# Filling TensorE's waits in the preparation of an AdaLN block with products that nobody reads

## The chip, the cores and the metric

The kernel runs on one core of one Trainium2 chip. The metric is the device time of one execution in microseconds, the median of three runs. The core has five engines with queues of their own: TensorE (PE), VectorE (DVE), ScalarE (ACT), GpSimd (POOL) and SyncE (SP), which here only issues DMAs. They wait for one another by semaphores.

## What is computed

One transformer block with adaptive layer norms, for x of 2 x 1024 tokens of 128 float32 values:

```python
mod = (_silu(L0_c) @ L0_wmod).reshape(2, 6, 1, -1)
sa, ca, ga, sb, cb, gb = (mod[:, i] for i in range(6))
ga = (2 * (ga >= 0) - 1) * jnp.maximum(jnp.abs(ga), 0.25)   # gb alike
h = _layernorm(x) * (1 + ca) + sa
x = x + ga * attention(h)     # 16 heads of 8, k and q layer-normed per head, causal, softmax, Wo, bo
h = _layernorm(x) * (1 + cb) + sb
x = x + gb * experts(h)       # 8 experts, one for each token, 256 places each, 128 -> 512 -> 128
```

## The kernel before, in words

Tokens are held in 16 tiles of 128, eight for each batch row (b = 0, 1). Each engine has one program, written out by hand in its order, so a wait holds up all that stands behind it on that engine.

**Preparation.** TensorE first transposes the small inputs (L1254 to L1257, after the small loads and GpSimd's constants), then multiplies the modulation weights by silu(c) (L1264, L1265). VectorE copies the small transposes out, makes the statistics of x (L759, L764), silu's last steps (L794 to L796), half of the normalised tiles (L801), the modulation columns (L805 to L808) and the centred weights wqk (L810 to L817). ScalarE makes the other half of the tiles (L615). TensorE transposes all eight tiles (L1268, L1273), ScalarE applies the modulation on the way out of PSUM to hT (L634), and TensorE projects q and k together (`project_qk`, L1280, eight products of 256 columns, in float32) and v (`project_v`, L1287). ScalarE squares the q and k (L642, into the two buffers of sq), VectorE sums the squares by head (L834), ScalarE takes roots (L650), VectorE inverts them (L841) and scales (L844) to qkn. In ScalarE's order the standard deviations of the other batch's tiles (`token_std(2)`, L607) stand ahead of the squares, and they wait for VectorE's moments (L764). TensorE transposes qkn (L1292), ScalarE scales it (L685), and it is split in three bf16 parts: the first and the residue by VectorE (L859, L862), the second by ScalarE (L668), the third by GpSimd (L548). Between these, ScalarE normalises the tiles of batch 1 (L615), and TensorE transposes them (L1317). Then batch 1 goes through L634, L1280, L1287, L642, L834 and so on in the same way. VectorE works out between the two, after its last residue, a bound on the scores (L867 to L889, with one root on ScalarE, L696) and copies silu(c) to full width (L893), before the sums of batch 1.

**Copies into the stack.** The parts are placed row by row in the tile stack, in four groups of heads (quads). SyncE issues ten copies for each quad of batch 0 (L392), 40 in all, after semaphore q_r has counted four residues (L862); GpSimd issues the eight of the third parts.

**Main loop.** 144 units of four blocks of scores: TensorE multiplies (`scores`, L1397), ScalarE exponentiates (L711), GpSimd masks on the diagonal (L570), TensorE multiplies by the values (`values`, L1429). Units 0 to 9 are round 0, units 10 to 35 begin with round 1. In each of the first two rounds of a batch, units 0 and 5 wait for a quad of the stack:

```python
                if r % BATCH < 2 and u % 5 == 0:
                    stack_there(pe, b, 2 * (r % BATCH) + u // 5)
```

Scores run four units ahead of the values. The router's steps, output projections and the second batch's split stand at fixed units among them. The sixteen units of the experts come last (L1509 to L1577), and their results, in four buffers of the tile ye (L1220, L1221), are added to the output by GpSimd (L593).

**Names that the change touches.** psS are three PSUM tiles of two banks (psS[0] gets the projections of the first half, L1280), psM is one bank. sq is the tile of the squares, 128 x 2 x 512 float32, read last by L834 for batch 1. Each of the four places in TensorE's program: its start (before L1252), after the small transposes (L1259), after `project_v` of batch 0 (before the loop of L1292), and after the wait for q_n 4, before the projections of batch 1.

Of the kernel before, what the change touches and what calls it, by code (L numbers as in the profile page):

```python
# [6 lines left out]
BF16 = mybir.dt.bfloat16  # L7
# [6 lines left out]
P = 128  # L14
# [16 lines left out]
def adaln_block(nc, x, Wk, Wq, Wv, Wo, bo, kln_w, kln_b, qln_w, qln_b,  # L31
                router_w, w1, b1, w2, b2, c, wmod, out):
    B, T, D = x.shape
# [69 lines left out]
    def masked(n):  # L103

        return any(j == i for _, j, i in BLOCKS[n])

    def runs(blocks, joins):

        found = []
        for k in range(len(blocks)):  # L110
# [16 lines left out]
          (118, 3, "turn"), (120, 3, "project"), (122, 2, "counts"), (124, 3, "rstd"), (126, 3, "centre"),  # L127
          (127, 3, "modulate"), (128, 3, "turn_h"), (130, 3, "logits"), (138, 3, "counts")]
    ORDER = [(stage, step) for _, stage, step in AT if step not in ("rstd", "centre")] + [(STAGES - 1, step) for step in STEPS]
    ON_PE = [step for step in ORDER if step[1] != "modulate"]  # L130
    SIDE = {1: ("rows", 0), 8: ("bias", 0), 10: ("parts", 0), 14: ("parts", 1), 20: ("parts", 2), 24: ("parts", 3),
# [25 lines left out]
    NY = 4  # L157
# [7 lines left out]
    with ExitStack() as ctx:  # L165
        def sb(name, shape, dt=F32):
            return ctx.enter_context(nc.sbuf_tensor(name, shape, dt))

        def ps(name, shape):
            return ctx.enter_context(nc.psum_tensor(name, shape, F32))  # L170

        def sem(name):
            return ctx.enter_context(nc.semaphore(name))


        psS = [ps(f"psS{i}", [P, 2, 512]) for i in range(NPS)]
        psV = ps("psV", [P, 512])
        psM = ps("psM", [P, 512])
# [12 lines left out]
        zeros = sb("zeros", [P, XW * SPE])  # L191
        epsc = sb("epsc", [P, 1])
        warm = sb("warm", [P, 1])

        xt = sb("xt", [P, TT, D])
        wst = sb("wst", [P, 2, D])
# [35 lines left out]
        sq = sb("sq", [P, 2, 512])  # L232
# [46 lines left out]
        xeT = sb("xeT", [P, 2, P])  # L279
        hid = qkn[:, :, :, :].rearrange("p t a d -> p (t a d)")[:, 0:2 * FC * P].rearrange(  # L280
            "p (b f c) -> p b f c", b=2, f=FC)
        ye = sb("ye", [P, NY, D])
        yw = gsign[:, :, :, :].rearrange("p b i d -> p (b i) d")
        b2b = xn

# [8 lines left out]

        k_pool = sem("k_pool")
        k_sp = sem("k_sp")
        c_T = sem("c_T")
        c_cp = sem("c_cp")
        c_exp = sem("c_exp")
# [207 lines left out]
        def _(pool):  # L507
# [54 lines left out]
            def mask_units():  # L562
                sent = 0
                for n in range(TOTAL):
                    if masked(n):
                        pool.wait_ge(s_exp, n + 1)
                        for k, (_, j, i) in enumerate(BLOCKS[n]):
                            if j == i:
                                v = pbuf[n % NPB][:, :, P * k:P * k + P]
                                ins = nc.gpsimd.affine_select(  # L570
                                    out=v, in_=v, compare_op=ALU.is_ge, fill=0.0, base=0,
                                    pattern=[[0, 2], [1, P]], channel_multiplier=-1)
                        ins.then_inc(s_mask, 1)
                    if n in SCATTERS:
                        if sent == 0:
                            pool.wait_ge(z_d, 16 * 2 * E)
                        for t in range(sent, sent + SCATTERS[n]):
                            scatter(t)
                        sent += SCATTERS[n]
                return sent  # L580
# [156 lines left out]
        def _(dve):  # L737
            chain = [0]
            V = nc.vector
# [41 lines left out]
                                       op0=ALU.mult, op1=ALU.mult).then_inc(n_f, 1)  # L781


            V.memset(epsc[:, :], EPS).then_inc(c_ep, 1)
            V.memset(psV[:, :], 0.0)
            V.memset(stack[0][:, 0, :, :].rearrange("p h t -> p (h t)").bitcast(F32), 0.0).then_inc(k_st[0], 1)
# [462 lines left out]
        @block.tensor  # L1249
        def _(pe):  # L1250
            T_ = nc.tensor
            pe.wait_ge(k_pool, K_POOL)  # L1252
            pe.wait_ge(l_small, 96)
            T_.transpose(psM[:, 0:B], crow[:, :], ident[0:B, 0:B])  # L1254
            T_.transpose(psM[0:HD, 4:8], lnr[:, :], ident[0:4, 0:4])
            for f in range(FC):
                ins = T_.transpose(psM[:, 32 + E * f:32 + E * f + E],  # L1257
                                   b1r[:, P * f:P * f + P], ident[0:E, 0:E])
            ins.then_inc(c_T, 1)  # L1259
            pe.wait_ge(c_silu, 1)  # L1260
            pe.wait_ge(c_cp, 2)
            pe.wait_ge(l_wm, 16)
            for a in range(2):
                T_.matmul(psM[:, 64 + B * a:64 + B * a + B], wm[:, D * a:D * a + D], sT[:, :], start=True, stop=True)  # L1264
            T_.matmul(psM[:, 72:76], e8[:, :], lnT[:, :], start=True, stop=True).then_inc(c_mod, 1)  # L1265
            pe.wait_ge(n_xn, 1)
            for t in range(4):
                ins = T_.transpose(psN[:, P * t:P * t + P], xn[:, t, :], ident[:, :])  # L1268
            ins.then_inc(n_T, 1)
# [6 lines left out]
            def project_qk(dst, t0):  # L1276

                for t in range(2):
                    at = (t0 + t) * P
                    ins = T_.matmul(dst[:, 256 * t:256 * t + 256], hT[:, at:at + P],  # L1280
                                    wqk[:, :, :].rearrange("p a d -> p (a d)"), start=True, stop=True)
                return ins

            def project_v(dst, t0):
                for t in range(4):
                    at = (t0 + t) * P
                    ins = T_.matmul(dst[:, P * t:P * t + P], hT[:, at:at + P], wv[:, :], start=True, stop=True)  # L1287
                return ins

            def transpose_qk(dst, half, a):  # L1290
                for t in range(4):
                    ins = T_.transpose(dst[:, P * t:P * t + P], qkn[:, 4 * half + t, a, :], ident[:, :])  # L1292
                return ins
# [6 lines left out]
                    project_qk(psS[n // 2][:, n % 2, :], 2 * n).then_inc(q_mm, 1)  # L1300
            for half in range(2):
                project_v(psO[half], 4 * half).then_inc(v_mm, 1)
            for n in range(4):
                half, a = divmod(n, 2)
                pe.wait_ge(q_n, 2 * half + 2)
                if n < 2:
                    pe.wait_ge(n_h, n + 1)
                else:
                    pe.wait_ge(q_f, n - 1)
                transpose_qk((psN, psM)[n % 2], half, a).then_inc(q_T, 1)  # L1310


            for half in range(2):
# [3 lines left out]
                    ins = T_.transpose(psO[half][:, P * t:P * t + P], xn[:, 4 * half + t, :], ident[:, :])  # L1317
                ins.then_inc(n_T, 1)
            pe.wait_ge(q_n, 4)
            for half in range(2):  # L1320
                pe.wait_ge(n_h, 3 + half)
                for n in range(2 * half, 2 * half + 2):
                    project_qk(psS[n // 2][:, n % 2, :], 2 * n).then_inc(q_mm, 1)
# [290 lines left out]
```

## Time and profile before

| what | value |
|---|---|
| median of 3 runs | 252.88 us (252.79 to 253.08) |
| the profiled execution, its own time | 252.25 us |
| its span, first to last instruction | 250.4 us |
| TensorE busy | 201.8 us (81%) |
| ScalarE busy | 180.8 us (72%) |
| VectorE busy | 147.7 us (59%) |
| GpSimd busy | 113.5 us (45%) |
| mean granted clock of TensorE | 0.919 |

The profile is of one execution. Busy times are of the page's first part; the times of rows are microseconds from the span's start. The granted clock is 1.00 at 2.4 GHz and 0.50 at 1.2 GHz; the mean over a stretch lies between where the clock changed within it. A float32 product shows as two records.

### The profile page before, as it was taken

Reading aid. Unit: us, or ns where it says so; the run is one execution under the profiler, and the core shown is the slowest. Engines: PE = TensorE matmul, PEld = TensorE weight load, DVE = VectorE, ACT = ScalarE, POOL = GpSimd, SP = SyncE. Lnnn points to the kernel's source line nnn. Section 1 sums busy time; section 2 is a strip of 40 time slices with the busy share of each in tenths; the row PEclk is TensorE's granted clock in tenths of the full one; section 3 lists DMA queues with packets and bytes.
Section 4 is the critical chain, followed back from the end, with each engine's and each line's share of the span. In section 5 each row is a group of like instructions: output and inputs, shape, how many; then the busy total and the mean of one; then the engine's idle time right before and its main releaser. Section 6 shows DMA issues by size and latency. Waiting matters only on the chain.

```text
span 250.4 us, 7303 instructions
## 1 busy us (share of the span) xinstructions
PE 201.8 (81%) x2789; PEld 135.2 (54%) x2789; DVE 147.7 (59%) x533; ACT 180.8 (72%) x257; POOL 113.5 (45%) x192
## 2 busy tenths in 40 slices
PE   0397569495888999999599999999989739989970
PEld 0376556142443444443146657757757528989960
DVE  6878798752386569420012885655472466889960
ACT  2458856977489899999789898899999723434420
POOL 8600364357140505045546562373344210768783
PEclk9999558679799999999979999999999975999997
DMA  5400017343776034344422232234231052253342
GB/s 153 133 1 0 0 44 182 98 98 93 194 171 230 27 96 103 95 103 107 109 65 65 65 109 65 64 113 125 57 108 38 3 131 83 36 108 35 31 36 20
DMA packets 24925, 21.26 MB, mean 85 GB/s; under 512 B 3486, under 2 KB 20399, under 8 KB 24884
## 3 DMA queue, kind: packets, MB, share of 16 engines
q1 hardware_dynamic: 21812, 18.17, 27.3%
q0 software_dynamic: 3072, 2.54, 6.6%
q8 instruction: 26, 0.43, 0.8%
q14 instruction: 15, 0.12, 0.2%
HBM read 8.13 MB, written 5.34 MB: 54 GB/s over the span
## 4 chain that ended last, share of the span: by engine, by line
PE 56%; DVE 17%; ACT 12%; issue 7%; DMA 4%; POOL 1%; SPq 1%; POOLq 1%; ACTq 0%; DVEq 0%
PE psV L1429 21%; PE psS L1397 11%; ACT pbuf L711 8%; PE psS L1280 5%; PE psS L1522 5%; PE psM L1577 2%; PE psM L1463 2%; PE psM L1468 2%; PE psM L1473 2%; PE psS L1577 2%; PE psM L1443 2%; DMA dispatched_last<-h,slot 1%; DMA stack<-dispatched_last 1%; ACT xn L615 1%; DMA b1r<-in_L_ffn_b 1%
## 5 line engine op out<-in xcount | busy, mean ns | idle before, releaser
L711 ACT ACTIVATE pbuf<-psS 128x1024 f32<-128x1024 f32 x144 | 135.7, 1057 | 16.2 <-PE psS L1397 10.3
L570 POOL TENSOR_SCALAR_AFFINE_SELECT pbuf<-pbuf 128x256 f32<-128x256 f32 x128 | 53.7, 440 | 84.2 <-ACT pbuf L711 83.2
L1429 PE MATMUL psV<-pbuf,vz 128*18 128x128 f32 (+1 forms) x1760 | 79.3, 315 | 1.0 <-DVE ots L1000 1.0
L1429 PEld LDWEIGHTS psV<-pbuf,vz 128*18 128x18 f32 x1760 | 45.7, 99 | 26.4 <-issue 17.5
L1397 PE MATMUL psS<-stack 64*128 64x256 bf16 (+3 forms) x480 | 48.9, 305 | 11.9 <-issue 6.4
L1397 PEld LDWEIGHTS psS<-stack 64*128 64x128 bf16 x480 | 17.4, 95 | 38.2 <-ACT pbuf L711 17.5
L593 POOL DMA_INDIRECT out<-ye,back x16 | 25.0, 1565 | 7.1 <-issue 4.2
L731 ACT ACTIVATE qkn<-psS,b1c 128x128 f32<-128x128 f32 x32 | 10.0, 363 | 17.6 <-PE psS L1522 17.4
L1000 DVE COPY ots<-psV 128x512 f32<-128x512 f32 x8 | 5.5, 689 | 25.0 <-PE psV L1429 25.0
L1522 PE MATMUL psS<-xeT,stack 128*128 128x128 f32 x128 | 19.0, 296 | 0.7 <-DVE xeT L1153 0.7
L556 POOL DMA_INDIRECT dispatched<-h,slot x14 | 13.8, 984 | 9.3 <-DVE slot L1123 5.7
L1522 PEld LDWEIGHTS psS<-xeT,stack 128*128 128x128 f32 x128 | 17.3, 210 | 1.1 <-DVE xeT L1153 1.1
L1280 PE MATMUL psS<-wqk,hT 128*128 128x256 f32 x32 | 11.9, 553 | 3.0 <-ACT hT L634 3.0
L548 POOL TENSOR_TENSOR parts<-res,parts 128x512 bf16<-128x512 f32 x4 | 5.1, 1287 | 19.6 <-ACT parts L668 19.6
L1280 PEld LDWEIGHTS psS<-wqk,hT 128*128 128x128 f32 x32 | 9.2, 294 | 5.7 <-issue 3.7
L1058 DVE COPY attnT<-psM 128x512 f32<-128x512 f32 (+1 forms) x10 | 5.8, 584 | 10.6 <-PE psM L1463 10.6
L1240 DVE TENSOR_SCALAR qkn<-psS,b1c 128x128 f32<-128x128 f32 x32 | 9.7, 344 | 1.1 <-PE psS L1522 0.2
L1577 PE MATMUL psS<-stack,qkn 128*128 128x128 f32 x64 | 9.0, 285 | 0.3 <-issue 0.3
L904 DVE TENSOR_SCALAR qkf<-psM,lncol 128x512 f32<-128x512 f32 x4 | 3.2, 810 | 9.0 <-PE psM L1292 9.0
L1577 PEld LDWEIGHTS psS<-stack,qkn 128*128 128x128 f32 x64 | 8.2, 201 | 0.6 <-ACT qkn L731 0.6
L1577 PE MATMUL psM<-stack,qkn 128*128 128x128 f32 x64 | 8.5, 276 | 0.0
L1577 PEld LDWEIGHTS psM<-stack,qkn 128*128 128x128 f32 x64 | 7.8, 192 | 0.0
(205 smaller groups left out, 270.0 us busy)
## 6 DMA issues: line engine op xcount, KB each, us to landing
stack<-parts SPq DMA_DIRECT2D x88, 64.0 KB, 2.1
stack<-in_L_ffn_w SPq DMA_DIRECT2D x32, 128.0 KB
dispatched<-zeros SPq DMA_DIRECT2D x8, 132.0 KB, 2.0
dispatched_last<-zeros SPq DMA_DIRECT2D x8, 132.0 KB, 1.9
xe<-dispatched SPq DMA_DIRECT2D x4, 264.0 KB, 4.0
xt<-in_L_attn_x SPq DMA_DIRECT2D x2, 512.0 KB, 3.8
stack<-spare SPq DMA_DIRECT2D x4, 256.0 KB, 6.1
out<-xt SPq DMA_DIRECT2D x3, 256.0 KB, 2.5
```

Of the source, the lines that this page charges most:

```text
L556: nc.gpsimd.indirect_dma_start(out=(xl_dram if stage == STAGES - 1 else xs_dram)[:, :], out_offset=bass.IndirectOffsetOnAxis(ap=slot[:, t: ...
L570: ins = nc.gpsimd.affine_select(out=v, in_=v, compare_op=ALU.is_ge, fill=0.0, base=0, pattern=[[0, 2], [1, P]], channel_multiplier=-1)
L593: nc.gpsimd.indirect_dma_start(out=out_rows, out_offset=bass.IndirectOffsetOnAxis(ap=back[:, half, e:e + 1], axis=0), in_=ye[:, n % NY, :] ...
L711: nc.scalar.activation(pbuf[n % NPB][:, :, :], psS[n % NPS][:, :, :], ACT.Exp).then_inc(s_exp, 1)
L731: ins = nc.scalar.activation(hid[:, n % 2, f, :], psS[n % 2][:, 0, P * f:P * f + P], ACT.Relu, bias=b1c[:, f, e:e + 1])
L1058: V.tensor_copy(attnT[:, P * h0:P * h0 + w], psM[:, 0:w]).then_inc(t_v, 1)
L1240: ins = V.tensor_scalar(hid[:, n % 2, f, :], psS[n % 2][:, 1, P * (f - 2):P * (f - 1)], b1c[:, f, e:e + 1], 0.0, ALU.add, ALU.max)
L1280: ins = T_.matmul(dst[:, 256 * t:256 * t + 256], hT[:, at:at + P], wqk[:, :, :].rearrange("p a d -> p (a d)"), start=True, stop=True)
L1397: ins = T_.matmul(psS[n % NPS][:, g, P * k:P * k + w], stack[b][rows, 1, p, j * P:j * P + P], stack[b][rows, 0, p, i * P:i * P + w], start ...
L1429: ins = T_.matmul(psV[r0:r0 + 2 * VW, c[0] * P:(c[0] + len(c)) * P], vz[:, b * NT + j, p // 4, p % 2 * 2 + g, z:z + 2 * VW], src[:, at[0]: ...
L1522: ins = T_.matmul(psS[n % 2][:, f // 2, P * (f % 2):P * (f % 2) + P], w1s[:, e, P * f:P * f + P], xeT[:, n % 2, :], start=True, stop=True)
L1577: ins = T_.matmul((psN, psM)[n % 2][:, 0:D], hid[:, n % 2, f, :], w2s[:, e, D * f:D * f + D], start=(f == 0), stop=(f == FC - 1))
```

## The change

A bf16 tile warmth of 128 x 512 is set to 1.0 by VectorE's first instruction. TensorE multiplies it by its own first 128 columns 9 times at its start, 12 times after the small transposes, 8 times after the first batch's projections and 10 times before those of the second, each into a PSUM bank that is overwritten before it is next read. The tile ye is no longer allocated: it is the first half of sq.

```diff
--- before.py
+++ after.py
@@ -191,6 +191,7 @@
         zeros = sb("zeros", [P, XW * SPE])
         epsc = sb("epsc", [P, 1])
         warm = sb("warm", [P, 1])
+        warmth = sb("warmth", [P, 512], BF16)
 
         xt = sb("xt", [P, TT, D])
         wst = sb("wst", [P, 2, D])
@@ -279,7 +280,7 @@
         xeT = sb("xeT", [P, 2, P])
         hid = qkn[:, :, :, :].rearrange("p t a d -> p (t a d)")[:, 0:2 * FC * P].rearrange(
             "p (b f c) -> p b f c", b=2, f=FC)
-        ye = sb("ye", [P, NY, D])
+        ye = sq[:, 0, :].rearrange("p (y d) -> p y d", y=NY)
         yw = gsign[:, :, :, :].rearrange("p b i d -> p (b i) d")
         b2b = xn
 
@@ -294,6 +295,7 @@
 
         k_pool = sem("k_pool")
         k_sp = sem("k_sp")
+        k_w = sem("k_w")
         c_T = sem("c_T")
         c_cp = sem("c_cp")
         c_exp = sem("c_exp")
@@ -781,6 +783,7 @@
                                        op0=ALU.mult, op1=ALU.mult).then_inc(n_f, 1)
 
 
+            V.memset(warmth[:, :], 1.0).then_inc(k_w, 1)
             V.memset(epsc[:, :], EPS).then_inc(c_ep, 1)
             V.memset(psV[:, :], 0.0)
             V.memset(stack[0][:, 0, :, :].rearrange("p h t -> p (h t)").bitcast(F32), 0.0).then_inc(k_st[0], 1)
@@ -1249,6 +1252,14 @@
         @block.tensor
         def _(pe):
             T_ = nc.tensor
+
+            def keep_warm(count, dst):
+
+                for _ in range(count):
+                    T_.matmul(dst, warmth[:, 0:P], warmth[:, :], start=True, stop=True)
+
+            pe.wait_ge(k_w, 1)
+            keep_warm(9, psS[0][:, 0, :])
             pe.wait_ge(k_pool, K_POOL)
             pe.wait_ge(l_small, 96)
             T_.transpose(psM[:, 0:B], crow[:, :], ident[0:B, 0:B])
@@ -1257,6 +1268,7 @@
                 ins = T_.transpose(psM[:, 32 + E * f:32 + E * f + E],
                                    b1r[:, P * f:P * f + P], ident[0:E, 0:E])
             ins.then_inc(c_T, 1)
+            keep_warm(12, psS[0][:, 0, :])
             pe.wait_ge(c_silu, 1)
             pe.wait_ge(c_cp, 2)
             pe.wait_ge(l_wm, 16)
@@ -1300,6 +1312,7 @@
                     project_qk(psS[n // 2][:, n % 2, :], 2 * n).then_inc(q_mm, 1)
             for half in range(2):
                 project_v(psO[half], 4 * half).then_inc(v_mm, 1)
+            keep_warm(8, psM[:, :])
             for n in range(4):
                 half, a = divmod(n, 2)
                 pe.wait_ge(q_n, 2 * half + 2)
@@ -1317,6 +1330,7 @@
                     ins = T_.transpose(psO[half][:, P * t:P * t + P], xn[:, 4 * half + t, :], ident[:, :])
                 ins.then_inc(n_T, 1)
             pe.wait_ge(q_n, 4)
+            keep_warm(10, psS[0][:, 0, :])
             for half in range(2):
                 pe.wait_ge(n_h, 3 + half)
                 for n in range(2 * half, 2 * half + 2):
```

## Rows read from the trace of the kernel before

**Rows 1.** The page's slices of the span: granted clock in tenths, 40 slices of 6.26 us.

```profile
PEclk9999558679799999999979999999999975999997
```

**Rows 2.** L1280 on PE by stretches: us, busy (records), clock, DMA share, GB/s.

```profile
14.94:18.64 3.70, 3.70 (x9) 1.00 0.01 2
18.64:20.29 1.65, 1.65 (x9) 1.00 0.00 0
...
33.65:39.12 5.47, 5.47 (x13) 0.50 0.45 99
```

**Rows 3.** Timeline of PE: start, us, line, operation, records, idle before and releaser.

```profile
6.28 0.57 PE L1257 MATMUL psM<-ident,b1r 8*128 8x8 f32 x4
10.45 1.02 PE L1264 MATMUL psM<-sT,wm 128*128 128x2 f32 x4 [3.59 <-DVE sT L796]
...
12.79 1.11 PE L1268 MATMUL psS<-ident,xn 128*128 128x128 f32 x4 [0.82 <-DVE xn L801]
...
21.18 1.06 PE L1287 MATMUL psS<-wv,hT 128*128 128x128 f32 x8
24.05 0.66 PE L1292 MATMUL psS<-ident,qkn 128*128 128x128 f32 x4 [1.80 <-DVE qkn L844]
...
27.21 1.09 PE L1292 MATMUL psS<-ident,qkn 128*128 128x128 f32 x4 [2.06 <-ACT qkf L685]
...
29.79 1.06 PE L1317 MATMUL psS<-ident,xn 128*128 128x128 f32 x4
33.65 6.39 PE L1280 MATMUL psS<-wqk,hT 128*128 128x256 f32 x16 [2.79 <-ACT hT L634]
...
42.52 1.02 PE L1330 MATMUL psS<-wm,silub 128*128 128x512 f32 x2
...
103.58 0.60 PE L1397 MATMUL psS<-stack 64*128 64x512 bf16 x4
```

**Rows 4.** Timeline of PE from 58 us.

```profile
63.29 0.61 PE L1397 MATMUL psS<-stack 64*128 64x512 bf16 x2 [3.75 <-issue]
```

**Rows 5.** L711 (exponentials) on ACT by stretches, columns as in rows 2.

```profile
0.00:61.30 61.30, 14.38 (x15) 0.83 0.31 80
```

**Rows 6.** Timeline of SP from 30 us.

```profile
33.32 28.43 SPq L392 DMA_DIRECT2D stack<-parts  x40
```

**Rows 7.** DMA issues from 30 to 70 us: count, KB each, median us to landing.

```profile
stack<-parts SPq DMA_DIRECT2D x40, 64.0 KB, 2.5
```

**Rows 8.** Timeline of DVE.

```profile
1.05 0.48 DVE L785 MEMSET psV<- 128x512 f32 x1
...
12.66 0.15 DVE L805 COPY modc<-psM 128x2 f32<-128x2 f32 x1
...
13.83 0.36 DVE L817 COPY wqk<-wcen 128x128 f32<-128x128 f32 x2
...
21.12 0.69 DVE L834 TENSOR_REDUCE var<-sq 128x64 f32<-128x512 f32 x1 [0.18 <-ACT sq L642]
...
32.54 0.69 DVE L862 TENSOR_TENSOR res<-qkf,parts 128x512 f32<-128x512 f32 x1
...
37.30 0.34 DVE L893 COPY silub<-sT 128x128 f32<-128x128 f32 x2
38.20 1.28 DVE L834 TENSOR_REDUCE var<-sq 128x64 f32<-128x512 f32 x2 [0.56 <-ACT sq L642]
...
40.70 0.69 DVE L834 TENSOR_REDUCE var<-sq 128x64 f32<-128x512 f32 x1 [0.25 <-ACT sq L642]
```

**Rows 9.** Timeline of ACT from 12 us.

```profile
14.01 0.78 ACT L634 ACTIVATE hT<-psS,modc 128x512 f32<-128x512 f32 x1 [0.62 <-PE psS L1268]
...
16.45 0.30 ACT L607 ACTIVATE nw<-mv,epsc 128x8 f32<-128x8 f32 x1 [0.88 <-DVE mv L764]
...
28.28 0.63 ACT L668 ACTIVATE parts<-res 128x512 bf16<-128x512 f32 x1 [0.55 <-DVE res L862]
28.82 0.76 ACT L685 ACTIVATE qkf<-psS,lncol 128x512 f32<-128x512 f32 x1
```

## The prediction

> **What bounds the kernel now.** I first read the busy slices: TensorE is the busiest engine, but the change sits in the first 45 us, where its digits are low and its granted clock sinks to half [rows 1]. The two levels are 2.4 GHz (1.00) and 1.2 GHz (0.50). Next come the stretches of the two weight projections, L1280. The first has 9 records in the 3.70 us from 14.94 and 9 in the 1.65 us from 18.64 (records that straddle count twice); the second has 13 records in 5.47 us at 0.50 [rows 2]. So up to 18.64 the first one really ran at the lower level: the 1.00 printed there is only what stands before the first recorded change of clock. The transposes agree: four at 12.79 take 1.11 us, like the four at 27.21 (1.09 us, clock 0.50), while four at 24.05 take 0.66 us [rows 3]. The clock fell at 25.5, after an idle stretch from 22.24 to 24.05 and eight short transposes.
>
> What does the preparation deliver, and who waits for it last? The page lists the main loop's first stall: TensorE starts unit 15 at 63.29 after 3.75 us of idling that no engine's semaphore explains [rows 4]. Exactly 15 exponentials had run by 61.3 [rows 5], and unit 15 is unit 5 of its round, one that waits for the copies of the fourth quad (`stack_there`). SyncE issues the 40 copies of batch 0 back to back from 33.32 to 61.75, 0.71 us each [rows 6]; the last issue begins near 61.15, and a copy lands 2.5 us after its issue by the median of these 40 [rows 7], so at about 63.3 to 63.7. That is the start of unit 15. **The end of the preparation is thus the start of SyncE's queue at 33.3 plus 30 us**, and not the start of the main loop at 44 to 46. SyncE starts when the fourth residue is made (VectorE L862, 32.54 to 33.23) [rows 8].
>
> **The change part by part.**
>
> One multiply, 512 columns in bf16. The nearest row is L1397 at full clock with bf16 and 512 columns: four in pairs, so two steps, in 0.60 us; the run-out of a group is 0.16 us (L1287 begins 21.18, ends 22.24, while eight records take 0.89 by their spacing), which leaves 0.22 us a step [rows 3]. Upper bound: a float32 record of L1330, two of them in 1.02 us with their run-out, 0.43 us each [rows 3]. I take 0.22 at full and 0.43 at half clock, by the bf16 row.
>
> The memset of warmth on VectorE: 512 values, like psV's 0.48 us [rows 8], at 0.9 us. VectorE's memsets end 0.5 us later (about 6.35), and it then waits for TensorE's first transposes, which end at 6.85 [rows 3]. Hidden; without that cover it would cost its 0.48 us.
>
> Nine multiplies. They start at about 1.4 and take 3.9 us at half clock: done by 5.3, before the small transposes, whose last four start at 6.28 [rows 3] behind two others of about 0.1 us. Cost zero; at the upper price (0.86 at half clock, 7.7 us) they would end at 9.1 and hold everything up, which the bf16 row makes unlikely. They may raise the clock.
>
> Twelve multiplies from 6.9. At full clock 2.6 us: done at 9.5, before the silu ends and L1264 starts at 10.45. At half clock 5.2 us: done at 12.0, and L1264 and L1265 (now 10.45 to 11.98) would end at 13.5 instead. VectorE waits for them at 12.66 and has then 1.53 us to the end of wqk at 14.19 [rows 8], so wqk would be ready near 15.0, where L1280 now starts at 14.94 [rows 2]: 0.1 us.
>
> What a full clock at 12.79 would give (case A). The first four transposes save 0.45 us: hT (L634) starts at 13.55 instead of 14.01 [rows 9], L1280 at 14.45, after wqk at 14.19. Its eight multiplies, two records each, take 0.43 us each at full clock (half of 0.85, from 13 records in 5.47 us), 3.4 us in all, and the last is at 17.9 instead of 20.4. But the squares on ScalarE stand behind L607 (16.45 to 16.75) [rows 9], which waits for VectorE's moments and not for TensorE. So the first square starts at 16.77, the first sum at 17.39, and four sums at the spacing of L834 x2 (1.28 us a pair [rows 8]) end near 20.0, where now the fourth ends at 21.81 [rows 8]. **Of 2.5 us, 1.8 us pass on**, to SyncE's start, the gate and the end.
>
> Does it hold? After the twelve, TensorE is idle from 9.5 to 10.45, does six small products of 2 and 4 columns in under 1 us, and is idle again until 12.79. That resembles the stretch 22.24 to 25.5, idle 1.8 us and then eight transposes, at whose end the clock fell. I take it that the clock is back at half before 12.79, and that L1280 runs as now. **Term: 0 us.** The bounds are 0 and -1.8. The Trainium skill speaks for the other end: "TensorE: Matmul & The Clock Gate", in its section on why this matters, advises only against long idle gaps between bursts, and none here is long, so by it the clock would stay up and the time would be that of case A. The fall at 25.5 after gaps of about 2 us is what I hold against it.
>
> Eight multiplies from 22.24. The clock is full there, 1.7 us, ending at 24.0; the transposes wait until 24.05 anyway. Clock full beyond 25.5: the transposes at 27.21 then take 0.4 us less, but their reader L685 starts at 28.82 behind L668 (28.28 to 28.91) [rows 9], which waits for VectorE; now the four are done near 28.3. Worth nothing.
>
> Ten multiplies after the transposes of L1317 end at 30.85 [rows 3] (29.3 at full clock). With these 4.3 us (half) TensorE is busy throughout and the clock rises while they run, so they are done at 33 to 35.1; the second L1280 starts at 33.65 or up to 1.5 us later. At full clock it takes 3.4 us (plus at most 0.5 for the second hT, ready at 34.7) instead of 6.4: 2.5 us earlier in the usual case. **What is late next:** VectorE is busy until 37.98 with the bound on the scores and silub (L893) [rows 8], in order ahead of the sums. So the sums run from 38.0, and with each square waiting for a buffer end at 40.6 instead of 41.39 [rows 8]: 0.75 us of 2.5. And all of that is before unit 0; the gate at 63.29 does not move. Units 0 to 14 merely finish 0.75 us earlier and TensorE idles 4.5 us instead of 3.75. **Term: 0 us.** For the same reason 1.5 us of delay would vanish in the gap.
>
> ye in sq's place: sq is last read at 41.39, ye first written in the last stage; same sizes, same instructions. Cost zero.
>
> Sum: 0 for the forecast. The profiled execution took 252.25 us (span 250.4 and 1.85 around it), 0.6 under the median; the terms are differences and are set against 252.88.
>
> **The rivals.**
>
> A, the clock holds to the first projection: 252.88 - 1.8 = 251.1. For it: no idle gap left in 0 to 15 us exceeds 1.7 us, and the clock may be raised twice. Against: the fall at 25.5. A partial form (the rise comes earlier than 18.64) gives part of it, and a shifted loop meets later falls of the clock differently.
>
> B, the gate is not the copies but something that follows the loop: then the 0.75 us of the second set pass through, 252.1 alone, and 250.3 with A. For it: the wait is named only "issue". Against: unit number and landing time coincide.
>
> C, slower: the eight multiplies meet a half clock. They then end at 25.7 instead of 24.0, the transposes of L1292 begin 1.6 us late, the second qkf (26.95 now) comes 0.7 late, and the chain through L668 and L862 to SyncE's start moves by 0.5 to 0.7 us: 253.5. It decides if the clock is at 0.50 at 22.24. Against: 7.3 us of dense multiplication precede it, and now the clock is full there.
>
> D, the multiplies do not move the clock at all, because a product of ones counts for nothing: 252.9; it has the time of the forecast, and is within its chance.
>
> **How the numbers follow.** Differences of about 0.2% (0.5 us) are what a measurement of this kernel can tell from none. Forecast (with D) 0.52; A, whole or in part, over 0.5 us, 0.28; B, also with A, 0.10; C and small mishaps 0.10. Predicted is the likeliest case, 252.8 (0.1 for partial gains). The range goes from A with 0.2 of luck, 250.9, to near C, 253.3; beyond it lie A with B, and C's upper part. Within the likeliest case alone: 252.5 to 253.1. Faster: A and B, 0.38; same 0.52; slower 0.10.
>
> **What the changed profile would show.** Right: the nine and twelve end before 6.1 and 10.4; transposes at 12.8 still take 1.1 us for four; the second L1280 takes about 4 us; VectorE's last sum ends near 40.6; SyncE starts its 40 copies near 33.3 and unit 15 starts near 63.3, after a longer idling of TensorE. Wrong: SyncE's start near 31.5 with four transposes at 12.8 in 0.66 us (A); unit 15 well before 30 us after SyncE's start (B); L1292 starting near 25.7 (C).

## The result, and the profile after

The changed kernel takes 249.89 us (median of 4 runs, 248.46 to 250.73) against 252.88; the ratio is 0.9875 with an interval of 0.9827 to 0.9923. The profiled execution took 250.26 us, its span is 248.4 us. Three microseconds were gained where none were forecast. The ratios in this document leave out executions more than 1.5% above a kernel's fastest; means are of all executions.

TensorE's timeline of the changed kernel (start, length, line, idle before; L1259 is the helper that does the multiplies nobody reads):

```profile
1.53 4.02 PE L1259 MATMUL psS<-warmth 128*128 128x512 bf16 x9 [1.53 <-DVE warmth L786]
...
5.72 0.57 PE L1268 MATMUL psM<-ident,b1r 8*128 8x8 f32 x4
6.23 3.22 PE L1259 MATMUL psS<-warmth 128*128 128x512 bf16 x12
...
11.32 0.66 PE L1280 MATMUL psS<-ident,xn 128*128 128x128 f32 x4 [1.22 <-DVE xn L804]
...
13.00 3.69 PE L1292 MATMUL psS<-wqk,hT 128*128 128x256 f32 x16 [0.38 <-ACT hT L636]
...
27.14 2.59 PE L1259 MATMUL psS<-warmth 128*128 128x512 bf16 x10
30.23 3.72 PE L1292 MATMUL psS<-wqk,hT 128*128 128x256 f32 x16 [0.50 <-ACT hT L636]
...
59.18 0.61 PE L1411 MATMUL psS<-stack 64*128 64x512 bf16 x2 [3.48 <-issue]
```

The nine and the twelve fit where they were expected to, the nine at 0.45 us each, so at half clock; the twelve took 3.22 us, between the 2.8 of a full and the 4.4 of a half clock in other traces below, so the clock rose while they ran. But the four transposes of x (L1280 here, L1268 before) start 1.47 us earlier and take 0.66 us instead of 1.11, and the first projection (L1292, before L1280) 3.69 us: the clock held. Unit 15 starts at 59.18, 4.11 us earlier than in [rows 4]. SyncE's timeline and VectorE's say what came before it:

```profile
30.00 27.64 SPq L394 DMA_DIRECT2D stack<-parts  x40
```

```profile
8.23 0.22 DVE L797 TENSOR_SCALAR silu<-silu 128x2 f32<-128x2 f32 x1
...
15.79 2.69 DVE L837 TENSOR_REDUCE var<-sq 128x64 f32<-128x512 f32 x4
...
34.95 2.69 DVE L837 TENSOR_REDUCE var<-sq 128x64 f32<-128x512 f32 x4 [0.62 <-issue]
```

SyncE starts its 40 copies at 30.00 instead of 33.32 [rows 6]: 1.47 us because the transposes start earlier, and 1.85 us from there on, which is case A of the prediction (its four sums run back to back from 15.79 to 18.48, as worked out there). The 1.47 us are not the clock's. VectorE's first silu step, on 128 x 2 values, took 1.18 us from 8.79 in the profile before and 0.22 from 8.23 here, so it ended 1.52 us earlier, 0.56 by its start and 0.96 by its length. Rows of VectorE and of GpSimd in the kernel before, which the prediction had not looked at:

```profile
8.79 1.18 DVE L794 TENSOR_SCALAR silu<-silu 128x2 f32<-128x2 f32 x1
10.00 0.17 DVE L795 RECIPROCAL silu<-silu 128x2 f32<-128x2 f32 x1
```

```profile
8.76 0.28 POOL L534 TENSOR_SCALAR_AFFINE_SELECT upper<-onesb 128x128 bf16<-128x128 bf16 x1
9.00 0.94 POOL L536 MEMSET mask<- 128x1024 f32 x1
```

The long step ends just when GpSimd's memset of the mask does (9.94). The Trainium skill, "SBUF — State Buffer", section "Who interferes with whom", says that a tensor_scalar of VectorE can, in its two-port modes, take the pair of SBUF ports that it shares with GpSimd, and that whoever comes second is blocked for the whole of the other's instruction. The ends in the rows fit it; the order does not show, as the step is recorded from 8.79, before the memset's start at 9.00.

Of the 4.11 us of lead at unit 15, 2.0 are left at the end. The stretches of TensorE's clock (length, busy, records, clock) show where it goes:

```profile
24.50:27.50 3.00, 3.00 (x14) 0.50 0.02 5
30.23:33.79 3.56, 3.56 (x17) 1.00 0.31 74
...
59.00:65.00 6.00, 5.82 (x50) 0.50 0.92 201
120.00:126.50 6.50, 5.73 (x61) 0.50 0.13 42
```

From its start unit 15 meets a half clock for 6 us, where it was 3.1 us before, and near 120 us the half clock lasts 6.8 us instead of 3.4. From unit 15 to the copy of round 1's sums 0.47 us are given back, from round 2's to round 3's 1.33, and 0.3 after round 7's.

### The profile page after: what moved, and what is told of

Read it like the earlier page. It is cut to its first block, busy times and chain, and to the rows that moved or that the text cites. A ratio compares the mean times of both kernels' runs of the same rounds, so it can differ in the third digit from the quotient of the medians.

```text
span 248.4 us, 7380 instructions
## 1 busy us (share of the span) xinstructions
PE 211.4 (85%) x2827; PEld 136.1 (55%) x2828; DVE 146.5 (59%) x534; ACT 180.3 (73%) x257; POOL 113.0 (45%) x192
## 4 chain that ended last, share of the span: by engine, by line
PE 60%; DVE 17%; ACT 12%; issue 7%; POOLq 1%; POOL 1%; ACTq 0%; DVEq 0%
PE psV L1443 22%; PE psS L1411 11%; ACT pbuf L713 9%; PE psS L1536 7%; PE psS L1591 3%; PE psM L1591 3%; PE psM L1477 2%; PE psM L1482 2%; DVE bst L761 2%; PE psM L1487 2%; PE psM L1457 2%; PE psS L1292 1%; DVE stack L789 1%; ACT xn L617 1%; PE psM L1304 1%
## 5 line engine op out<-in xcount | busy, mean ns | idle before, releaser
L1443 PEld LDWEIGHTS psV<-pbuf,vz 128*18 128x18 f32 x1760 | 46.1, 100 | 26.3 <-issue 17.4
L1411 PE MATMUL psS<-stack 64*128 64x256 bf16 (+3 forms) x480 | 50.0, 306 | 9.3 <-issue 6.4
L595 POOL DMA_INDIRECT out<-sq,back x16 | 24.9, 1556 | 6.7 <-issue 3.0
L1003 DVE COPY ots<-psV 128x512 f32<-128x512 f32 x8 | 5.5, 689 | 26.3 <-PE psV L1443 26.3
L1259 PE MATMUL psS<-warmth 128*128 128x512 bf16 x31 | 9.8, 480 | 1.5 <-DVE warmth L786 1.5
L1292 PE MATMUL psS<-wqk,hT 128*128 128x256 f32 x32 | 7.4, 385 | 0.9 <-ACT hT L636 0.9
```

The costliest lines, as they stand in the source:

```text
L595: nc.gpsimd.indirect_dma_start(out=out_rows, out_offset=bass.IndirectOffsetOnAxis(ap=back[:, half, e:e + 1], axis=0), in_=ye[:, n % NY, :] ...
L1259: T_.matmul(dst, warmth[:, 0:P], warmth[:, :], start=True, stop=True)
L1411: ins = T_.matmul(psS[n % NPS][:, g, P * k:P * k + w], stack[b][rows, 1, p, j * P:j * P + P], stack[b][rows, 0, p, i * P:i * P + w], start ...
L1443: ins = T_.matmul(psV[r0:r0 + 2 * VW, c[0] * P:(c[0] + len(c)) * P], vz[:, b * NT + j, p // 4, p % 2 * 2 + g, z:z + 2 * VW], src[:, at[0]: ...
```

## The experiments

Means and medians are of device times in us, each beside the kernel before on the same chip. The first three groups ran on one chip, the last two on another.

**Each place for itself.** Four kernels from the changed one, with calls of keep_warm left out (p12 keeps 9 and 12, p34 keeps 8 and 10):

```diff
-            keep_warm(9, psS[0][:, 0, :])     # out in p34, p2
-            keep_warm(12, psS[0][:, 0, :])    # out in p34, p1
-            keep_warm(8, psM[:, :])           # out in p12, p1, p2
-            keep_warm(10, psS[0][:, 0, :])    # out in p12, p1, p2
```

> Only the 9 and the 12 multiplies (places one and two), none in places three and four. Theory, now that the changed kernel's trace is known: the whole gain is made in the first projection chain, before SyncE's 40 copies start, so this kernel has nearly all of it: SyncE's start near 30.0 instead of 33.3, unit 15 near 59.5 to 60, median 249.5 to 250.8. The rival, that the multiplies of places three and four carry the gain (the second projection ends 6 us earlier in the changed kernel), expects 252 to 253.

> Only the 8 and the 10 multiplies (places three and four). Theory: the second projection runs at full clock (about 3.7 us instead of 6.4), but SyncE's start stays at 33.3 and unit 15 at 63.3; median 252.5 to 253.1. Rival (the gate is not SyncE's copies): 252.1 or less, 250.1 if the full 2.7 us pass. It also has the memset and TensorE's wait for it, without multiplies at the start: if the small transposes still start at 6.15, the memset has no part in their being 0.55 us earlier.

> Only the 9 multiplies at the start. They raise the clock once, near 5 to 7 us, and nothing holds it afterwards. Theory: the first transposes of x and the projection run at half clock again, at least in part; what remains is the earlier start of the small transposes (5.6 instead of 6.15) with the escape of VectorE's L797 from GpSimd's memset (1.18 us before, 0.22 in the changed kernel), worth 1.5 us together: 251.4. If the earlier start is chance of the loads: 252.9.

> Only the 12 multiplies after the small transposes. They start at half clock, run for up to 5.2 us and delay the modulation products by up to 1.5 us, but raise the clock before the first transposes of x. Theory: first projection at full clock, squares behind VectorE's moments: a gain of 1.0 to 1.8 us, 251.1 to 251.9; SyncE's start 31.5 to 32.3. Rival (the clock's help needs both places): 252.9 or slower.

| kernel | median (range, runs) | ratio to before | SyncE's start | unit 15 |
|---|---|---|---|---|
| before | 252.96 (252.0 to 254.84, 11) | | 33.32 | 63.29 |
| p12 | 251.05 (248.57 to 253.22, 6) | 0.9888 (0.9841 to 0.9936) | 33.61 | 63.42 |
| p34 | 249.29 (248.55 to 253.88, 7) | 0.9822 (0.9785 to 0.9859) | 32.89 | 62.50 |
| p1 | 249.90 (247.87 to 251.1, 6) | 0.9836 (0.9791 to 0.9881) | 33.18 | 63.89 |
| p2 | 249.33 (246.78 to 252.16, 6) | 0.9828 (0.9780 to 0.9877) | 30.54 | 60.22 |

(The two columns at the right are of the one profiled execution; for before, of the profile shown ahead of the prediction.) The theory that the first chain has the whole gain fell here: every subset gains, even nine multiplies at the start, with SyncE's start where it was. (p12's one trace had the long silu step, 1.83 us, and the clock fell before the projection.) In p34 the second projection took 3.72 us and unit 15 still came 29.6 us after SyncE's start, so its gain did not pass there either. What p1, p2 and p34 had in common lay in the main loop: from the copy of round 2's sums to that of round 3's they took 26.3, 26.1 and 26.6 us, before 28.1 and p12 28.8.

**What is left without the clock.** Traces of the same kernels again, the multiplies shrunk (pad39), and all of them taken out (none, which also drops TensorE's wait for k_w):

```diff
-                    T_.matmul(dst, warmth[:, 0:P], warmth[:, :], start=True, stop=True)
+                    T_.matmul(dst[0:8, 0:4], warmth[:, 0:8], warmth[:, 0:4], start=True, stop=True)
```

> The kernel before once more, for a second trace of it. Theory (its slow parts belong to the program): silu's first step (VectorE L794) again takes 1.2 to 1.8 us beside GpSimd's memsets, the second fall of the clock with the 2.7 us stall of TensorE stands again near 121 to 124 us, SyncE's start near 33.3. Rival (chance of each execution): one of the three differs by more than 0.5 us.

> The changed kernel once more, with its spread. Theory: its time hangs on where the falls of the clock meet the work, so its runs spread over 2 us or more, around 250; the stall of 2.7 us near 118 to 121 stands again, since it belongs to the place of the instructions in TensorE's program.

> The changed kernel with each of the 39 multiplies shrunk to 8 x 4 results of 8 columns: the same number of instructions in the same places, but next to no work. Theory one (the gain comes from the clock): 252.5 to 253.5, as before. Theory two (part of it comes from the added instructions, which move the later ones against the fetches of TensorE's program): faster than before by 1 us or more, and the changed kernel is faster than this one only by what the earlier chain saves, 0 to 2 us.

> No multiply and no wait for warmth: what is left of the change is VectorE's memset and the results in the squares' buffer. Theory: TensorE's program is that of before, so the stall near 121 to 124 us is back at 2.7 us and the time is that of before, 252.5 to 253.5. Rival (the memset's shift of VectorE or the buffer carry the gain that all four partial kernels had in common): 250 to 251.5.

before_again took 248.56 us in its one execution, and its trace shows chance: the small loads landed 0.56 us earlier, silu's first step started at 8.22, and it slipped past GpSimd. SyncE started at 30.97. Rows of VectorE and of TensorE:

```profile
8.22 0.22 DVE L794 TENSOR_SCALAR silu<-silu 128x2 f32<-128x2 f32 x1
```

```profile
5.59 0.23 PE L1254 MATMUL psM<-ident,crow 2*128 2x2 f32 x1 [5.59 <-DMA b1r<-in_L_ffn_b]
...
11.31 1.12 PE L1268 MATMUL psS<-ident,xn 128*128 128x128 f32 x4 [0.89 <-DVE xn L801]
```

The transposes start at 11.31, as in the changed kernel's profile, with no multiply before them. So 1.47 us of the profile's lead can come to either kernel: of the 17 traces without an added wait for silu, the step took 0.21 to 0.31 us in five and 1.18 to 1.83 in twelve. after_again had a median of 249.13 (6 runs), pad39 251.75 (12 runs; ratio 0.9978, 0.9935 to 1.0020), none 252.66 (12 runs; 1.0037, 0.9992 to 1.0082). The memset and the shared buffer bring nothing, as forecast; the 39 instructions without their work little; and the stall of 2.67 us stood again in the changed kernel as expected, 3.03 us long (near 118 to 121).

In after_again the clock did not hold. TensorE by stretch, and its timeline:

```profile
12.20:15.00 2.80, 2.80 (x9) 0.50 0.01 3
```

```profile
5.68 0.39 PE L1268 MATMUL psM<-ident,b1r 8*128 8x8 f32 x4
6.00 2.77 PE L1259 MATMUL psS<-warmth 128*128 128x512 bf16 x12
...
11.31 0.71 PE L1280 MATMUL psS<-ident,xn 128*128 128x128 f32 x4 [1.50 <-DVE xn L804]
11.99 1.09 PE L1285 MATMUL psM<-ident,xn 128*128 128x128 f32 x4
13.05 4.75 PE L1292 MATMUL psS<-wqk,hT 128*128 128x256 f32 x16
```

It fell near 11.8, after the idle gap from 9.8 to 11.3, as the prediction had it, and the projection took 4.75 us. Of the eight traces here with full multiplies at both first places, the clock fell near 12 in five and held in three. The rows tell the two kinds apart well before 12. In the five that fell (after_again, p12, m12, silu_after, v17g) the last small transposes took 0.39 us, so the clock was full after the nine, and twelve multiplies took 2.8 us (v17g's eight 1.9). In the three that held (after, after_third, gate_after) the small transposes took 0.57 us, and the twelve 3.2 to 4.4, so the clock rose only while they ran. p2, which has the twelve alone, is of the second kind: 4.81 us for them, then four transposes in 0.66. So an early rise went with a fall near 12 and a late one with a clock that held, in nine traces of nine; no experiment shows that the one makes the other.

**The same instructions, half of them full.** m12 has the 9 and 12 full and the rest shrunk, m34 the reverse; gate_before moves the last quad's ten copies; pad9 has nine shrunk multiplies and no other.

```diff
             # m12: pad(8, ...), pad(10, ...); m34: pad(9, ...), pad(12, ...); pad9: pad(9, ...) alone
             # gate_before: SyncE
-            for quad in range(1, QUADS):
+            for quad in range(1, QUADS - 1):
             # and GpSimd, behind its eight
+            pool.wait_ge(q_r, 4)
+            for part in range(2):
+                stack_part(pool, 0, QUADS - 1, part, st_d[0][QUADS - 1])
```

> All 39 instructions in their places, so that TensorE's later program lies as in the changed kernel, but only the 9 and the 12 are full multiplies, the 8 and the 10 are shrunk. Theory (the clock's help is made in the first projection chain): most of the gain of the changed kernel over the shrunk one, so 249.5 to 250.7 where before has 252 to 252.9. Rival (any place helps alike): half of it or less.

> The reverse of m12: only the 8 and the 10 are full multiplies. Theory: the second projection runs at full clock but SyncE's start and unit 15 do not move, so the time of the shrunk kernel and of before, within 0.5 us. If the 1.8% gain of the kernel with these two places alone was the second projection, this one has it too: 248.5 to 250. If that was the place of the instructions, it does not.

> The kernel before with the ten copies of the last quad of batch 0 issued by GpSimd after its own eight, instead of by SyncE as the last of 40. Theory (unit 15 waits for those copies): the idling of TensorE before unit 15 (3.75 us) goes or shrinks below 1 us, SyncE is done 7 us earlier, and 2 to 3.5 us are gained. Rival (the wait is something else): unit 15 still starts near 63.3 and the time is that of before.

> Nine shrunk multiplies at the start and no other, so no help for the clock, but 18 more instructions in TensorE's program. Theory (the three kernels with 9, 12 and 18 added multiplies gained 2 us behind unit 46 because their later instructions lie otherwise against the fetches of the program): the stretch between the copies of rounds 2 and 3 takes 26.1 to 26.7 us instead of 28.1 to 29.4, the clock does not fall near 121 us, and the time is 249.8 to 251 where before has 252 to 252.9. Rival (those gains were the clock's): the time of before.

| kernel | median (runs) | mean | ratio to before |
|---|---|---|---|
| before | 253.17 (29) | 252.86 | |
| m12 | 251.09 (12) | 250.82 | 0.9945 (0.9888 to 1.0003) |
| m34 | 250.67 (12) | 250.53 | 0.9944 (0.9901 to 0.9986) |
| gate_before | 248.15 (6) | 248.27 | 0.9882 (0.9816 to 0.9947) |
| pad9 | 249.89 (12) | 249.74 | 0.9921 (0.9871 to 0.9970) |

**pad9** gains 3.1 us in the mean with no help for the clock, as much as the change itself. Its timeline of TensorE, then the kernel before's:

```profile
122.83 0.61 PE L1413 MATMUL psS<-stack 64*128 64x512 bf16 x6 [0.82 <-ACT pbuf L713]
...
126.15 0.38 PE L1413 MATMUL psS<-stack 64*128 64x384 bf16 x3 [1.24 <-issue]
```

```profile
124.08 0.71 PE L1397 MATMUL psS<-stack 64*128 64x512 bf16 x6 [2.67 <-issue]
```

The stall that no engine explains is 1.24 us instead of 2.67, the clock does not fall after it, and VectorE's copies of rounds 2 and 3 show the stretch:

```profile
101.35 0.69 DVE L1003 COPY ots<-psV 128x512 f32<-128x512 f32 x1 [0.81 <-PE psV L1445]
...
127.59 0.69 DVE L1003 COPY ots<-psV 128x512 f32<-128x512 f32 x1 [14.66 <-PE psV L1445]
```

26.24 us, where before took 28.06: 1.8 of the 3.1 us. TensorE's program branches there over the second `maxima`. The stall goes with a fetch of the program. The DMA queues show packets of a queue named instruction; here are the two that count (packets, MB, share of the 16 engines), before's between 121.3 and 121.5, then pad9's between 123.7 and 123.9:

```profile
q8 instruction: 1, 0.02, 36.5%
```

```profile
q8 instruction: 1, 0.02, 28.5%
```

In all 20 traces such a packet starts 2.3 to 2.9 us before TensorE goes on after this stall. Where the stall is long (2.5 to 3.0 us, 14 traces) it starts within 0.7 us of the stall's beginning; where it is short (six traces) it starts 0.85 to 1.3 us ahead of it, while TensorE still works (p12, of the short kind, has a second gap of 1.1 us just before). Why it starts earlier with some numbers of added instructions, and that the branch sets it off, is argued from the place, not shown. With 9, 12, 17 (v17g, below) and 18 added multiplies the stretch was short, with 0, 21 and 39 long; so the 39 of the change do not gain here.

**gate_before** gains 4.6 us in the mean. SyncE's queue and TensorE's around unit 15:

```profile
32.27 22.11 SPq L392 DMA_DIRECT2D stack<-parts  x30
```

```profile
59.00 0.66 PE L1400 MATMUL psS<-stack 64*128 64x256 bf16 x6
59.98 1.06 PE L1432 MATMUL psV<-pbuf,vz 128*18 128x256 f32 x20 [0.32 <-DVE ots L1003]
```

The six records at 59.00 are unit 14's four and unit 15's first two, the latter from 59.27: the 3.75 us of idling are gone. The gain is above the 2 to 3.5 us expected; with the idling gone, the half clock that before had at unit 15 (63.0 to 66.4) is gone too, and the clock is full from 54.1 to 118.9. Unit 15 did wait for the last of SyncE's 40 copies; in all 17 traces with 40 of them it starts 28.8 to 30.7 us after the first. Case B of the prediction is out. m12 and m34 lie 0.7 and 1.0 us under pad39's mean of 251.55 (below), with standard errors of 0.6 and 0.4. m12's median is 0.4 us above the theory's range, and in its trace the clock fell near 12 and SyncE started at 33.40. For m34 0.5 was the most expected, and its trace (SyncE's start 32.80, unit 15 at 62.27) shows no way by which the second projection's 2.6 us reach the end: this part stays open.

**With the collision taken out, and the gate moved in both.** silu_after and silu_pad39 are the changed kernel and pad39 with one more wait; gate_after is the changed kernel with gate_before's edit; v17g has 9 and 8 multiplies at the first two places only, the wait and the moved copies.

```diff
             pool.wait_ge(k_pool, K_POOL)
+            pool.wait_ge(c_silu, 1)
```

> The changed kernel, with GpSimd waiting for silu before its memset of the mask, so that VectorE's silu steps never stand beside it. Theory: VectorE's L797 takes 0.2 to 0.3 us in every execution, the first transposes of x start near 11.3, and 0.7 to 1.5 us are gained over the changed kernel's median: 248 to 249.3. Rival (the collision only moves elsewhere): 249 to 250.

> The same with the 39 multiplies shrunk. Theory (the clock gives 1.0 to 1.9 us in the first projection chain and nothing in the second): 1.0 to 2 us slower than silu_after. Rival (the clock's part is larger, the second projection counts too): over 2.5 us slower. Rival (the clock gives nothing): within 0.5 us.

> The changed kernel with the last quad's ten copies issued by GpSimd, as in gate_before. Theory: with the wait before unit 15 gone, the start of the main loop counts, so the second projection's help (up to 0.8 us by VectorE's chain) adds to the first's: 2.5 to 4 us faster than gate_before, if the rest were equal: 244.5 to 246. Rival (only the first chain counts): 246 to 247.

> Nine and eight multiplies at the first two places only (34 more instructions, in the range in which the later program lay well), GpSimd's wait for silu, and the last quad's copies on GpSimd. Theory: first chain at full clock 1 to 1.8, silu 1.5 (in most executions), copies 3.5, place of the instructions 2: 243.5 to 246. Rival (they overlap): 246 to 247.5.

| kernel | median (runs) | mean | ratio to before |
|---|---|---|---|
| before | 252.55 (23) | 252.47 | |
| silu_after | 249.76 (12) | 249.34 | 0.9859 (0.9812 to 0.9905) |
| silu_pad39 | 248.89 (12) | 249.35 | 0.9850 (0.9812 to 0.9888) |
| gate_after | 245.76 (6) | 245.76 | 0.9674 (0.9607 to 0.9741) |
| v17g | 245.23 (6) | 245.17 | 0.9724 (0.9675 to 0.9773) |

The wait makes silu's first step 0.31 and 0.19 us in the two traces, and pad39 2.2 us faster than its mean in the other sets of runs; but then full and shrunk multiplies do not differ (0.0 us, standard error 0.7), as the second rival had it. In silu_after the clock had fallen at 12.1 and the projection took 4.97 us; in silu_pad39, without help, 4.44; SyncE started at 30.79 and 30.69. gate_after is 2.5 us faster than gate_before by means, and 2.1 if each is taken against before on its own chip (6.7 and 4.6), with a standard error of 1: with the wait for copies out of the way the change is worth about what it is worth with it. That is too wide to say whether more than the first chain's 1.8 counts. v17g and gate_after are the fastest kernels of the study, 7 us under before; the moved copies carry most of it.

**The pair once more.** The changed kernel and pad39 side by side:

> The changed kernel, beside pad39 on the same chip. Theory (the clock's help in the first chain is 0 to 1.9 us by where the clock's falls lie, and the fourth place's is swallowed): mean 249 to 250.3, 0.5 to 1.5 us under the shrunk one. Rival (the 2.4 us were real): 2 us or more under it. Rival (nothing): within 0.4 us of it.

> The changed kernel with all 39 multiplies shrunk. Theory: mean 250.3 to 251.5. Rival (2.4 us were real): 251.3 to 252.3. Rival (the multiplies give nothing): the mean of the changed kernel.

after_third: median 250.15, mean 250.28 (12 runs), ratio 0.9909 (0.9871 to 0.9948). pad39_again: median 251.37, mean 251.59 (12 runs), ratio 0.9949 (0.9889 to 1.0009). The full multiplies are worth 1.3 us in this set and were worth 2.4 in the earlier one, on the other chip. Together the changed kernel has a mean of 249.88 (18 runs) and pad39 251.55 (24 runs): 1.7 us, with a standard error of 0.4 (from 0.31 for either mean). With the silu pair, which showed 0.0, the three pairs give 1.2 (standard error 0.4). One rival is left: the long silu step stood in both traces of pad39 and in one of three of the changed kernel, and where it was taken out of both kernels the difference between them went. Whether the multiplies make it rarer, or the traces are too few to say, stays open. The trace of after_third is the cleanest for the clock, since silu did collide (1.43 us) and the clock held from the twelve on to 40.7. TensorE, then SyncE:

```profile
6.55 4.42 PE L1259 MATMUL psS<-warmth 128*128 128x512 bf16 x12
...
12.82 0.66 PE L1280 MATMUL psS<-ident,xn 128*128 128x128 f32 x4 [1.20 <-DVE xn L804]
...
14.50 3.69 PE L1292 MATMUL psS<-wqk,hT 128*128 128x256 f32 x16 [0.31 <-ACT hT L636]
...
31.73 2.64 PE L1292 MATMUL psS<-wqk,hT 128*128 128x256 f32 x11 [2.02 <-ACT hT L636]
```

```profile
31.51 27.77 SPq L394 DMA_DIRECT2D stack<-parts  x40
```

The transposes start where they did before [rows 3], the projection 0.44 us earlier, and SyncE starts 1.81 us earlier than in [rows 6]. Where the clock did not hold, the traces show how far the projection counts: in the eleven with the long silu step it started at 14.94 and took 4.24 us (pad39) to 5.89 (none), and SyncE started 27.8 us plus this length, to within 0.02 (32.04 to 33.70).

## Why the prediction was wrong

**The step that failed** is the one on whether the clock holds. The fall at 25.5 was read as what would happen in the new gap before 12.79, and the term was set to 0. It is what happens in some executions: in the profile after and in after_third the clock held, the four transposes took 0.66 us instead of 1.11 and the first projection 3.69 instead of 5.52, and SyncE started 1.8 us earlier; in after_again and silu_after it fell near 12. The prediction treated as one event what differs from execution to execution, and gave the held case 0.28. It also did not ask when the nine would raise the clock, by which the traces divide. The advice of the Trainium skill, "TensorE: Matmul & The Clock Gate", in its section on why this matters, against long idle gaps alone, by which the clock would stay up, was right for three traces of eight.

**The size of that case** was right, though its 251.1 us is 1.2 above the measured median: -1.8 us at SyncE's start was worked out, -1.85 and -1.81 measured, with the squares behind the standard deviations and the four sums back to back as described. That is against the one trace of before; pad39, whose clock rose earlier in the projection without help, started SyncE at 32.04, 1.3 us earlier than before did.

**The lower end** of the range missed for two things that were not in the sum. One is silu's first step: 1.18 us for 256 values stood in the trace, on the chain to the transposes, and was not asked about. When it passes GpSimd all is 1.47 us earlier, as in the profile after. The other is the scatter. Three runs within 0.3 us were taken for the kernel's spread; over all its runs, on two chips, the kernel before lies between 248.56 and 255.29 us (114 executions, mean 252.66, standard deviation 1.5). The profile's numbers are one draw, and so was the small sample. A range from 250.9 for a sample of four was narrow.

**The gate** was right and is shown: SyncE's start plus 30 us sets unit 15, and the second projection's 2.7 us do not move it. The four sums of batch 1 were to end at 40.6 and ended at 37.64 in the profile after, 0.4 us beyond the 3.3 of the whole chain's shift; 0.75 was forecast.

**Costs at nothing** held: the memset, the nine, the twelve at full clock, the eight, and the buffer (none: 1.0037). The ten ended at 29.7, half a microsecond ahead of hT. Case C did not come. Case D, that the multiplies do not move the clock, fell by the traces: with the nine or the twelve full it was up by 10.4 us at the latest, and in the ten traces with neither it rose at 14.9 or later.

**After unit 15** no term stood at all, and that was the second gap: 2.1 us of the lead were lost again to longer stretches at half clock, and in kernels with 18 to 36 more instructions 2 us were won against before (a multiply is two instructions).

How the 2.8 us between the means (252.66 for before, 249.86 for all 22 executions of the changed kernel) divide is known only roughly: 1.7 for the multiplies against shrunk ones, with the doubt that the silu pair leaves; 1.1 for what pad39 has over before, whose two ratios both have 1 in their intervals. The place of the instructions is a candidate for the second part, as pad9 shows that it can be worth 3 us, but pad39's own stretch from round 2 to 3 is long (28.5 and 29.4 us), so this part is not settled.

## What to carry to other kernels

Products that nobody reads can hold the clock over a preparation, though here they did so in three traces of eight, and what they save is what passes the next wait: follow the chain to the queue that starts last, here the 40 copies of one DMA queue, and ask first whether that queue can be split, which was worth more (4.6 us). If a trace shows the clock full already before the last block of such products, look whether it falls again before the work that it was meant for; the twelve alone may do better than the nine and the twelve, which one trace suggests and no pair of means shows. Before a gain of a percent is put down to an edit on TensorE, run the same number of instructions without the work: nine of them gained 3 us here. And a tiny instruction with a long duration on the critical chain is worth a question.

## What the runs showed of the hardware

Where the clock changes against the work differs between executions of one program: the rise during the first projection lay between 14.9 and 19.4 us in the ten traces of kernels without full multiplies at the first places, and with both first places filled the clock either fell near 12 (small transposes 0.39 us, five traces) or stayed (0.57 us, three). VectorE's step on 128 x 2 values took 0.2 to 0.3 us or 1.2 to 1.8 us, ending in the second case with GpSimd's memset near 9.95. TensorE stalls for 2.5 to 3.0 us at the second `maxima`, until 2.3 to 2.9 us after a packet of the instruction queue starts; with some numbers of added instructions the packet starts earlier against the stall, and 1.2 to 1.75 us are left.
